# A local attention layer whose values are projected once per tile and come back from device memory as overlapping stretches of 64 keys

## The chip, the cores and the metric

The kernel runs on the 8 cores of one Trainium2 chip. Each core works on one of two sequences and on one quarter of its rows where the work can be split; every core does the layer of this document in full for its sequence. The metric is the device time of the slowest core in microseconds (us), as a median of several runs; lower is better.

## The reference

The network has twelve layers; the one at stake takes x of 512 tokens by 128 channels through six depths of local attention and a gated feed-forward network (FFN).

```python
def attn_layer(x, Wqkv, qs, ksc, Wo):
    q, k, v = jnp.split(x @ Wqkv, 3, -1)          # 16 heads of 64
    q = l2norm(q) * qs
    k = l2norm(k) * ksc
    q = q * cos * scale + rotate_half(q) * sin * scale
    k = k * cos * inv + rotate_half(k) * sin * inv
    out = local_attention(q, k, v)                # blocks of 32 queries, 64 keys
    return out @ Wo                               # the block before and the own one
...
for i in range(DEPTH):                            # 6
    x = attn_layer(shift_tokens(x), Wqkv[i], q_scale[i], k_scale[i], Wo[i]) + x
    x = ffn_layer(shift_tokens(x), ln_g[i], ln_b[i], W1[i], b1[i], W2[i], b2[i]) + x
```

In local_attention each block of 32 queries sees 64 keys, its own block and the one before, under a band mask, with a softmax over them.

## The kernel before

The layer is the function l1_ffn. It keeps x with the 128 channels on the partitions and 512 tokens along the row, and works in tiles of 128 tokens: four tiles for each of six depths, 24 steps. The engines run one software pipeline whose order is written out by hand, a list of calls for each engine. In step s the tile a = s is projected to queries and keys, b = s - 1 gets its heads turned and its scores, c = s - 2 applies its probabilities, and e = s - 3 runs its FFN. Counting semaphores tie the engines together.

Queries and keys: project (L1851) makes 1024 columns on TensorE in the PSUM banks 0 and 1; ScalarE squares them (make_square, L2035); VectorE multiplies with the rotary tables (take_rotations, L2156 to L2158) and sums the squares (sum_squares, L2163). GpSimd adds the two halves of the rotation and scales by the inverse lengths (L2260, L2255). turn_heads brings head channels onto the partitions, scores (L1911) multiplies blocks of 32 queries with 64 keys, 64 matmuls for a tile, after a mask matmul (L1905). VectorE takes the maximum and subtracts it (L2187, L2191), ScalarE takes the exponential (take_exp, L2084) between two loads of activation tables, VectorE sums and scales (L2138, L2144), turn_probs (L1926) turns the result and ScalarE copies it to turned.

Values are never projected. With W_v and W_o of a head multiplied into one 128x128 matrix for each head (value_products, L1863, twice in each depth, copied to Wvo), the kernel needs only x under the probabilities. turn_windows (L1871) turns the four overlapping stretches of 64 tokens of a tile to put tokens on the partitions, copy_windows copies them, and apply (L1939) multiplies each with the probabilities of all heads of one parity at once: 128 channels by 8 heads by 32 queries.

```python
mm = nc.tensor.matmul(core.bank(6 + odd)[:, BLK // 2 * (j % 2):...],
                      xwin[half, u % 2, j, :], turned[half, :, WIN * j:WIN * j + WIN], start=True, stop=True)
```

As a head then has 128 channels, y of one tile fills four banks; apply has two rounds, before and after the scores, with a copy (copy_y, L2079) behind each. project_out (L1949) sums 16 matmuls, one for each head, with Wvo. The FFN of tile e is centre, variance, spread_std, widen (L1975), gate on VectorE (L2181) and narrow (L1985); add_ffn (L2195) adds it to x. SP's queue carries only the weights of the next depth. A shift of one token is kept in xs.

Of the kernel before, what the change touches and what calls it, by code (L numbers as in the profile page):

```python
# [1741 lines left out]
def l1_ffn_weights(core, mem):  # L1742

    io = core.io
    D = lambda n, d: io["L1_ffn_" + n][d]
    base, gains = core.buffer(mem, [P, 2, TILES, 2, D64], "base"), core.buffer(mem, [P, 2, 2, 2, D64], "gains")
    Wqk, W1, W2, vec = (core.buffer(mem, [P, 2] + s, n) for s, n in (([2 * INNER], "Wqk"), ([2 * DI], "W1"), ([3, P], "W2"), ([9], "vec")))
    WvT, Wo = core.buffer(mem, [P, WC, P], "WvT"), core.buffer(mem, [P, WC, P], "Wo")
    for_tokens = lambda d: [(Wqk[:, d % 2], D("Wqk", d)), (gains[:, d % 2], D("gains", d).unsqueeze(0).broadcast_to([P, 2, 2, D64]))]
    for_values = lambda d: [(WvT, D("WvT", d)), (Wo, D("Wo", d))]  # L1750
    for_ffn = lambda d: [(W1[:, d % 2], D("W1", d)), (W2[:, d % 2], D("W2", d)), (vec[:, d % 2], D("vec", d))]
    core.fetch("l1f", core.consts(mem, "band") + [(base, io["c_xpos"])] + for_tokens(0) + for_values(0) + for_ffn(0))
    return base, gains, Wqk, WvT, Wo, W1, W2, vec, for_tokens, for_values, for_ffn


def l1_ffn(core):
# [7 lines left out]
    with ExitStack() as mem:  # L1764
        sb = lambda shape, name="work", dtype=F32: core.buffer(mem, shape, name, dtype)
        core.start_ahead()
        base, gains, Wqk, WvT, Wo, W1, W2, vec, for_tokens, for_values, for_ffn = core.weights("l1f", mem, l1_ffn_weights)
        core.need("l1f")
        band, ident, before = sb([P, 2, BLK], "band", BF16), sb([P, P], "ident", BF16), sb([P, N], "before")
        table, Wvo = sb([P, 2, 2, TILES, 2, D64], "table"), sb([P, 2, H16, P], "Wvo")  # L1770
# [4 lines left out]
        prob, turned, xwin, y = sb([P, INNER], "prob"), sb([P, WC, P], "turned"), sb([P, 2, PER_TILE, P], "windows"), sb([P, H16, P], "y")  # L1775
# [5 lines left out]
        with core.stage("cleared", "narrowed", "shifted") as (block, cleared, narrowed, shifted):  # L1781
# [13 lines left out]
            def _(act):  # L1795
# [7 lines left out]
        block, tokens_loaded, values_loaded, ffn_loaded, table_made, made, squared, rotated, summed, rooted, floored, inverted, added, scaled, \  # L1803
            heads_turned, heads_copied, product_made, product_copied_a, product_copied_v, windows_turned, windows_copied, scores_ready, max_found, \
            max_taken, probs_ready, probs_summed, sums_inverted, probs_scaled, probs_turned, probs_copied, y_done, y_copied_a, y_copied_b, projected, \
            middle_ready, middle_added, centred, centre_squared, held, var_done, std_rooted, std_inverted, spread, gained, normed, gate_done, up_done, \
            gelu_done, gated, ffn_done, x_added, x_shifted = stream.enter_context(core.stage(
                "tokens_loaded", "values_loaded", "ffn_loaded", "table_made", "made", "squared", "rotated", "summed", "rooted", "floored", "inverted",
                "added", "scaled", "heads_turned", "heads_copied", "product_made", "product_copied_act", "product_copied_dve", "windows_turned",
                "windows_copied", "scores_ready", "max_found", "max_taken", "probs_ready", "probs_summed", "sums_inverted", "probs_scaled",  # L1810
                "probs_turned", "probs_copied", "y_done", "y_copied_even", "y_copied_odd", "projected", "middle_ready", "middle_added", "centred",
# [11 lines left out]

        @block.sync
        def _(sp):
            for d in range(1, DEPTH):
                if d >= 2:
                    sp.wait_ge(made, 2 * TILES * (d - 1))
                    sp.wait_ge(table_made, 2 * d)
                for dst, src in for_tokens(d):  # L1830
                    sp.dma_start(dst, src).then_inc(tokens_loaded, 16)
                sp.wait_ge(product_made, 2 * d)
                for dst, src in for_values(d):
                    sp.dma_start(dst, src).then_inc(values_loaded, 16)
                if d >= 2:
                    sp.wait_ge(x_added, TILES * (d - 1))
                for dst, src in for_ffn(d):
                    sp.dma_start(dst, src).then_inc(ffn_loaded, 16)

        @block.tensor  # L1840
        def _(pe):
            def project(s, kind):
# [4 lines left out]
                if s or kind:  # L1847
                    pe.wait_ge(rotated, 2 * s + kind)
                for half in range(2):
                    first = INNER * kind + BLK * half  # L1850
                    mm = nc.tensor.matmul(core.bank(half), xs[:, depth(s) % 2, WIN + P * tile(s):WIN + P * tile(s) + P],  # L1851
                                          Wqk[:, depth(s) % 2, first:first + BLK], start=True, stop=True)
                mm.then_inc(made, 1)

            def value_products(d, r):
                if d and r == 0:
                    pe.wait_ge(values_loaded, 32 * d)
                if d or r:
                    pe.wait_ge(heads_copied, 4 * (TILES * d + r - SCORES) + 3)
                for i in range(4):  # L1860
                    for odd in range(2):
                        half = slice(D64 * odd, D64 * odd + D64)
                        mm = nc.tensor.matmul(core.bank(6 + odd)[:, P * i:P * i + P], WvT[half, 4 * r + i, :], Wo[half, 4 * r + i, :], start=True, stop=True)  # L1863
                mm.then_inc(product_made, 1)

            def turn_windows(u):
                pe.wait_ge(heads_copied, 4 * u + 4)
                for j in range(PER_TILE):
                    b = PER_TILE * tile(u) + j
                    for odd in range(2):  # L1870
                        mm = nc.tensor.matmul(core.bank(4)[LOOK * odd:LOOK * odd + LOOK, P * j:P * j + P], xs[:, depth(u) % 2, WIN * b:WIN * b + LOOK],  # L1871
                                              core.const["ident"], start=True, stop=True)
                mm.then_inc(windows_turned, 1)

            def turn_heads(u, i):
# [3 lines left out]
                if i == 0:  # L1879
                    if live(u - 1):  # L1880
                        pe.wait_ge(windows_copied, u)
                    if live(u - 3):
                        pe.wait_ge(x_added, u - 2)
                elif i == 1:
                    if live(u - 2):
                        pe.wait_ge(y_copied_a, 2 * u - 2)
                elif i == 2:
                    if live(u - 2):
                        pe.wait_ge(y_copied_b, 2 * u - 2)
                else:  # L1890
                    pe.wait_ge(heads_copied, 4 * u + 1)
# [23 lines left out]
            def turn_probs(u, i):  # L1915
                if i == 0:
                    pe.wait_ge(probs_scaled, u + 1)
                weights_made = live(u + VALUES) and tile(u + VALUES) < 2
                if weights_made:
                    pe.wait_ge(product_copied_v if i else product_copied_a, 2 * depth(u + VALUES) + tile(u + VALUES) + 1)  # L1920
                elif live(u + 1):
                    pe.wait_ge(heads_copied, 4 * (u + 1) + 2 + i)
                elif live(u - 1):
                    pe.wait_ge(y_copied_b if i else y_copied_a, 2 * u)
# [4 lines left out]
            def apply(u, r):  # L1929
                if r == 0:  # L1930
                    pe.wait_ge(probs_copied, 2 * u + 2)
                    pe.wait_ge(windows_copied, u + 1)
                else:
                    pe.wait_ge(y_copied_a, 2 * u + 1)
                    pe.wait_ge(y_copied_b, 2 * u + 1)
                for j in range(2 * r, 2 * r + 2):
                    for odd in range(2):
                        half = slice(D64 * odd, D64 * odd + D64)
                        mm = nc.tensor.matmul(core.bank(6 + odd)[:, BLK // 2 * (j % 2):BLK // 2 * (j % 2) + BLK // 2].rearrange("p (m q) -> p m q", m=WC),  # L1939
                                              xwin[half, u % 2, j, :], turned[half, :, WIN * j:WIN * j + WIN], start=True, stop=True)  # L1940
                mm.then_inc(y_done, 1)

            def project_out(u):
                if live(u - 1):
                    pe.wait_ge(gained, u)
                for odd in range(2):
                    pe.wait_ge(y_copied_b if odd else y_copied_a, 2 * u + 2)
                    for g in range(odd, H16, 2):
                        mm = nc.tensor.matmul(small(0), Wvo[:, depth(u) % 2, g, :], y[:, g, :], start=(g == 0), stop=(g == H16 - 1))  # L1949
# [16 lines left out]
            def widen(u):  # L1966
                if depth(u) and tile(u) == 0:
                    pe.wait_ge(ffn_loaded, 48 * depth(u))
# [19 lines left out]
            for s in range(STEPS + FFN):  # L1988
# [13 lines left out]
                if live(a):  # L2002
                    if tile(a) < 2:
                        value_products(depth(a), tile(a))
# [21 lines left out]
        def _(act):  # L2026
# [10 lines left out]
            def copy_products(d, r):  # L2037
                act.wait_ge(product_made, 2 * d + r + 1)
                nc.scalar.copy(Wvo[:, d % 2, 4 * r:4 * r + 4, :], four(6)).then_inc(product_copied_a, 1)
# [963 lines left out]
```

## Time and the profile before

| | us |
|---|---|
| median of 3 runs | 1542.7 (1537.04 to 1566.61) |
| the profiled execution, its own time | 1526.16 |
| its span on core 3, the slowest | 1524.4 |
| spans of the 8 cores | 1500.2 to 1524.4 |
| window of the layer on core 3 | 514 to 1070 |

The profiled execution is one further run; rows of the trace add up to its time, not to the median. An engine's busy time counts its instructions from start to end; TensorE's weight loads stand apart as PEld and overlap its matmuls as PE. An fp32 matmul shows as two loads and two passes, a transpose as one. A bracket at the end of a row tells how long the engine was idle ahead of it and what released it.

### The profile page before, as it was taken

Reading aid. Unit: us, or ns where it says so; the run is one execution under the profiler, and the core shown is the slowest. Engines: PE = TensorE matmul, PEld = TensorE weight load, DVE = VectorE, ACT = ScalarE, POOL = GpSimd, SP = SyncE. Lnnn points to the kernel's source line nnn. Section 1 sums busy time; section 2 is a strip of 40 time slices with the busy share of each in tenths; the row PEclk is TensorE's granted clock in tenths of the full one; section 3 lists DMA queues with packets and bytes.
Section 4 is the critical chain, followed back from the end, with each engine's and each line's share of the span. In section 5 each row is a group of like instructions: output and inputs, shape, how many; then the busy total and the mean of one; then the engine's idle time right before and its main releaser. Section 6 shows DMA issues by size and latency. Waiting matters only on the chain. (4 is left out here: it accounts for less than half of the span.)

```text
span 1524.4 us, 27005 instructions; the slowest of 8 cores (1500.2 to 1524.4 us)
## 1 busy us (share of the span) xinstructions
PE 1185.5 (78%) x9908; PEld 846.7 (56%) x9908; DVE 857.1 (56%) x1956; ACT 797.4 (52%) x1559; POOL 277.8 (18%) x195
## 2 busy tenths in 40 slices
PE   4796789974979678898898889988443888859864
PEld 2685565643546356666566666767321445626753
DVE  4432335644845378777777877783233984335342
ACT  3211332224857357777777777776322876515332
POOL 1220000000000253543445354430000000001010
PEclk8785679986989699999999999999655998869885
DMA  2000028001000011010101100000159303100000
GB/s 57 11 1 1 1 65 249 1 22 62 1 1 1 32 43 33 29 47 30 46 2 44 33 29 16 2 2 2 33 166 243 111 2 96 75 1 1 1 1 3
DMA packets 42132, 60.75 MB, mean 40 GB/s; under 512 B 7207, under 2 KB 33569, under 8 KB 40689
## 3 DMA queue, kind: packets, MB, share of 16 engines
q1 hardware_dynamic: 40769, 58.51, 13.1%
q8 instruction: 81, 1.33, 0.4%
q10 hardware_dynamic: 1232, 0.50, 0.2%
q14 instruction: 50, 0.41, 0.1%
HBM read 47.93 MB, written 11.08 MB: 39 GB/s over the span
## 5 line engine op out<-in xcount | busy, mean ns | idle before, releaser
L2260 POOL TENSOR_TENSOR rows<-rows,sined 128x1024 f32<-128x1024 f32 x48 | 113.0, 2354 | 217.5 <-DVE sined L2158 217.5
L210 ACT ACT_TABLE_LOAD x104 | 133.4, 1283 | 32.4 <-PEq L145 30.7
L1525 PE MATMUL ps<-work,prob 128*128 128x128 f32 (+1 forms) x768 | 124.3, 289 | 18.2 <-ACT prob L1563 10.3
L1525 PEld LDWEIGHTS ps<-work,prob 128*128 128x128 f32 (+1 forms) x768 | 98.2, 151 | 59.8 <-ACT prob L1563 35.8
L1851 PE MATMUL ps<-Wqk,shifted 128*128 128x512 f32 x192 | 99.2, 642 | 17.1 <-DVE sined L2158 13.9
L1589 DVE TENSOR_REDUCE top<-ps 128x1 f32<-128x512 f32 (+1 forms) x128 | 72.7, 580 | 62.3 <-PE ps L1516 62.1
L2255 POOL TENSOR_TENSOR rows<-rows,lengths 128x1024 f32<-128x1024 f32 x48 | 91.1, 1901 | 60.2 <-DVE lengths L2134 58.5
L1563 ACT ACTIVATE prob<-ps,top 128x154 f32<-128x154 f32 (+1 forms) x192 | 83.7, 495 | 21.3 <-DVE top L1589 20.8
L1949 PE MATMUL ps<-y,Wvo 128*128 128x128 f32 x768 | 91.4, 277 | 0.7 <-ACT y L2079 0.7
L1436 POOL MEMSET values<- 77x1024 f32 (+1 forms) x3 | 3.7, 1233 | 483.3 <-PEq L145 483.3
L1949 PEld LDWEIGHTS ps<-y,Wvo 128*128 128x128 f32 x768 | 87.6, 192 | 2.7 <-ACT y L2079 1.1
L1516 PE MATMUL ps<-keys,queries 72*128 72x512 bf16 x128 | 53.6, 429 | 44.5 <-DMA keys<-keys_parts 26.1
L1490 ACT COPY turned<-ps 128x512 f32<-128x512 f32 (+1 forms) x128 | 73.8, 578 | 22.8 <-PE ps L1525 22.4
L2079 ACT COPY y<-ps 128x512 f32<-128x512 f32 x96 | 51.6, 589 | 58.4 <-PE ps L1939 58.4
L2035 ACT ACTIVATE square<-ps 128x1024 f32<-128x1024 f32 x48 | 49.2, 1025 | 53.5 <-PE ps L1851 53.5
L2144 DVE TENSOR_TENSOR prob<-prob,sums 128x1024 f32<-128x1024 f32 x24 | 75.3, 3139 | 0.8
L2156 DVE TENSOR_TENSOR rows<-ps,table 128x1024 f32<-128x1024 f32 x48 | 58.5, 1220 | 27.1 <-ACT square L2035 27.1
L1894 PE MATMUL ps<-work,rows 128*128 128x128 f32 x384 | 55.7, 279 | 7.1 <-POOL rows L2255 5.8
L1280 ACT ACTIVATE gated<-ps 128x512 f32<-128x512 f32 x36 | 21.5, 597 | 74.0 <-PE ps L1237 74.0
L1851 PEld LDWEIGHTS ps<-Wqk,shifted 128*128 128x128 f32 x192 | 34.2, 198 | 46.7 <-issue 28.3
L1894 PEld LDWEIGHTS ps<-work,rows 128*128 128x128 f32 x384 | 44.2, 142 | 26.4 <-POOL rows L2255 10.1
L2163 DVE TENSOR_REDUCE lengths<-square 128x16 f32<-128x1024 f32 x48 | 57.9, 1206 | 0.0
(544 smaller groups left out, 2665.5 us busy)
## 6 DMA issues: line engine op xcount, KB each, us to landing
relative<-rows SPq DMA_DIRECT2D x32, 288.0 KB, 5.2
window<-relative SPq DMA_DIRECT2D x16, 512.0 KB, 6.9
Wqk<-in_L_ffn_Wqk SPq DMA_DIRECT2D x6, 1024.0 KB, 5.6
WvT<-in_L_ffn_WvT SPq DMA_DIRECT2D x6, 512.0 KB, 3.7
Wo<-in_L_ffn_Wo SPq DMA_DIRECT2D x6, 512.0 KB, 4.7
gate<-in_L_ffn_gate SPq DMA_DIRECT2D x9, 256.0 KB, 8.2
up<-in_L_ffn_up SPq DMA_DIRECT2D x9, 256.0 KB, 8.3
down<-in_L_ffn_down SPq DMA_DIRECT2D x9, 256.0 KB, 9.1
```

The costliest lines, as they stand in the source:

```text
L210: self.nc.scalar.activation(self.spare[:, self.tables - 1:self.tables], self.const["cols"][:, 0:1], func)
L1490: copy(turned[:, quad % 2, h % QUAD:h % QUAD + G, :, P * t:P * t + P], turned_at(i)).then_inc(done, 1)
L1525: mm = nc.tensor.transpose(turned_at(i)[:, g, k, :], prob[:, i % PR, g, a:a + m], core.const["ident"])
L1563: ins = nc.scalar.activation(prob[:, i % PR, g, :], src[:, g, :], ACT.Exp, bias=top[:, i % PR, g:g + 1])
L1589: nc.vector.reduce_max(best, score(i), AX, negate=True).then_inc(max_found, 1)
L1851: mm = nc.tensor.matmul(core.bank(half), xs[:, depth(s) % 2, WIN + P * tile(s):WIN + P * tile(s) + P], Wqk[:, depth(s) % 2, first:first + ...
L1894: mm = nc.tensor.transpose(core.bank(bank)[:, P * c:P * c + P], rows[:, (2 * u + side) % 4, P * (4 * part + c):P * (4 * part + c) + P], co ...
L1949: mm = nc.tensor.matmul(small(0), Wvo[:, depth(u) % 2, g, :], y[:, g, :], start=(g == 0), stop=(g == H16 - 1))
L2144: nc.vector.tensor_tensor(by_head(prob), by_head(prob), per_head(sums), ALU.mult).then_inc(probs_scaled, 1)
L2156: nc.vector.tensor_tensor(out, a, tab(0, 0, D64), ALU.mult)
L2255: nc.gpsimd.tensor_tensor(a, a, per_head(lengths[:, u % 2, kind, :]), ALU.mult).then_inc(scaled, 1)
L2260: nc.gpsimd.tensor_tensor(a, a, sined[:, kind, :], ALU.add).then_inc(added, 1)
```

## The change

The values get a projection of their own. Wqkv holds query, key and value columns, the value columns ordered by the parity of the heads. In step s, after the key projection and the apply of tile c, project_values makes the 1024 value columns of tile a in banks 0 and 1; copy_values brings them to SBUF with tokens on the partitions, and SP stores them to a scratch tensor in device memory, waits for that, and reads the four overlapping stretches of 64 tokens back in two transfers, one for each half of the partitions, to by_window. The scratch starts with 32 rows of zeros. The next query projection uses the same two banks and waits for the copy.

apply has one round, behind the windows and ahead of the scores: for each head pair, window, low or high half and parity, one matmul with 64x64 weights and 32 columns, 64 in a tile. y of one tile then fills two banks, and project_out has 8 matmuls with W_o itself. value_products, turn_windows and their copies go. W_o becomes one of the FFN's transfers and is double buffered. On VectorE the second sum of squares moves ahead of the gate and the inverted lengths ahead of the maximum; on ScalarE copy_y comes once, behind root_lengths, with copy_values behind it. SP's loop becomes one over steps, with the weights of the next depth issued at the first and the last tile of a depth. In the diff, cut to its core, the bodies of removed functions are left out; they stand in the kernel above.

```diff
-    WvT, Wo = core.buffer(mem, [P, WC, P], "WvT"), core.buffer(mem, [P, WC, P], "Wo")
...
+    Wo = core.buffer(mem, [P, 2, WC, P], "Wo")
+    for_tokens = lambda d: [(Wqkv[:, d % 2], D("Wqkv", d)), (gains[:, d % 2], D("gains", d).unsqueeze(0).broadcast_to([P, 2, 2, D64]))]
+    for_ffn = lambda d: [(Wo[:, d % 2], D("Wo", d)), (W1[:, d % 2], D("W1", d)), (W2[:, d % 2], D("W2", d)), (vec[:, d % 2], D("vec", d))]
...
+        values, by_window = sb([P, 2, INNER], "values"), sb([P, 2, PER_TILE, BLK], "by_window")
+        scratch = nc.dram_tensor("values_of_tokens", (WIN + S, INNER), F32, kind="Internal")
...
+        def of_windows(u, odd):
+
+            return (by_window[D64 * odd:D64 * odd + D64, u % 2],
+                    bass.AP(scratch, P * tile(u) * INNER + BLK * odd, [[INNER, LOOK], [WIN * INNER, PER_TILE], [1, BLK]]))
+
         @block.sync
         def _(sp):
-            for d in range(1, DEPTH):
...
+            sp.dma_start(scratch.ap()[0:WIN, :].rearrange("t c -> (t c)").rearrange("(p a b) -> p a b", p=P, a=WC), k[:, :, 0:WIN]).then_inc(edge_stored, 16)
+            sp.wait_ge(edge_stored, 16)
+            for s in range(STEPS):
+                d = depth(s) + 1
+                if tile(s) == 0 and d < DEPTH:
+                    if d >= 2:
+                        sp.wait_ge(values_made, TILES * (d - 1))
+                        sp.wait_ge(table_made, 2 * d)
+                    for dst, src in for_tokens(d):
+                        sp.dma_start(dst, src).then_inc(tokens_loaded, 16)
+                if tile(s) == TILES - 1 and d < DEPTH:
+                    if d >= 2:
+                        sp.wait_ge(x_added, TILES * (d - 1))
+                    for dst, src in for_ffn(d):
+                        sp.dma_start(dst, src).then_inc(ffn_loaded, 16)
+                sp.wait_ge(values_copied, s + 1)
+                if s >= 2:
+                    sp.wait_ge(windows_loaded, 32 * (s - 1))
+                sp.dma_start(scratch.ap()[WIN + P * tile(s):WIN + P * tile(s) + P, :], values[:, s % 2]).then_inc(values_stored, 16)
+                sp.wait_ge(values_stored, 16 * (s + 1))
+                if s >= 2:
+                    sp.wait_ge(y_done, s - 1)
+                for odd in range(2):
+                    dst, src = of_windows(s, odd)
+                    sp.dma_start(dst, src).then_inc(windows_loaded, 16)
...
-                if s or kind:
-                    pe.wait_ge(rotated, 2 * s + kind)
+                if kind:
+                    pe.wait_ge(rotated, 2 * s + 1)
+                elif s:
+                    pe.wait_ge(values_copied, s)
...
+            def project_values(s):
+                pe.wait_ge(rotated, 2 * s + 2)
+                for odd in range(2):
+                    first = 2 * INNER + BLK * odd
+                    mm = nc.tensor.matmul(core.bank(odd), xs[:, depth(s) % 2, WIN + P * tile(s):WIN + P * tile(s) + P],
+                                          Wqkv[:, depth(s) % 2, first:first + BLK], start=True, stop=True)
+                mm.then_inc(values_made, 1)
...
-            def apply(u, r):
...
+            def apply(u):
+                pe.wait_ge(probs_copied, 2 * u + 2)
+                pe.wait_ge(windows_loaded, 32 * (u + 1))
+                for i in range(4):
+                    for j in range(PER_TILE):
+                        for low in range(2):
+                            for odd in range(2):
+                                half, m = slice(D64 * odd, D64 * odd + D64), 4 * low + i
+                                mm = nc.tensor.matmul(core.bank(6 + odd)[D64 * low:D64 * low + D64, P * i + WIN * j:P * i + WIN * j + WIN],
+                                                      by_window[half, u % 2, j, D64 * m:D64 * m + D64], turned[half, m, WIN * j:WIN * j + WIN], start=True, stop=True)
                 mm.then_inc(y_done, 1)
 
             def project_out(u):
+                if depth(u) and tile(u) == 0:
+                    pe.wait_ge(ffn_loaded, 64 * depth(u))
...
+                    pe.wait_ge(y_copied, 2 * u + 1 + odd)
+                    for i in range(4 * odd, 4 * odd + 4):
+                        mm = nc.tensor.matmul(small(0), Wo[:, depth(u) % 2, i, :], y[:, i, :], start=(i == 0), stop=(i == WC - 1))
...
-                    pe.wait_ge(windows_copied, u + 3)
+                    pe.wait_ge(heads_copied, 4 * (u + 2) + 4)
...
                 if live(c):
-                    apply(c, 0)
+                    apply(c)
+                if live(a):
+                    project_values(a)
                 if live(b):
-                    turn_windows(b)
                     scores(b)
-                if live(c):
-                    apply(c, 1)
...
+            def copy_values(s):
+                if s >= 2:
+                    act.wait_ge(values_stored, 16 * (s - 1))
+                act.wait_ge(values_made, s + 1)
+                nc.scalar.copy(values[:, s % 2], made_in).then_inc(values_copied, 1)
...
                     root_lengths(a)
                 if live(c):
-                    copy_y(c, 1)
+                    copy_y(c)
+                if live(a):
+                    copy_values(a)
...
                     take_rotations(a, 1)
+                if live(a):
+                    sum_squares(a, 1)
                 if live(e):
                     gate(e)
                 if live(a):
-                    sum_squares(a, 1)
+                    invert_lengths(a)
                 if live(b):
                     take_max(b)
-                if live(a):
-                    invert_lengths(a)
```

## Rows read from the trace of the kernel before

**Rows 1.** The page's list of busy times: engine, us, share of the span, instructions.

```profile
PE 1185.5 (78%) x9908; PEld 846.7 (56%) x9908; DVE 857.1 (56%) x1956; ACT 797.4 (52%) x1559; POOL 277.8 (18%) x195
```

**Rows 2.** Window of the layer: length, busy per engine, clock, DMA.

```profile
514.00:1070.00 556.00, 476.85 (x6173) 354.90 (x6173) 405.38 (x584) 397.11 (x726) 235.64 (x148) 0.98 0.09 27
```

**Rows 3.** The projections by their line: least, median, longest ns; first and last start.

```profile
L1851 PE MATMUL ps<-Wqk,shifted x192: 592/592/1222, 514.7 to 1017.1; 128*128 128x512 f32 x192
```

**Rows 4.** Timeline of one step: start, length, engine, line, idle before.

```profile
880.01 1.88 PE L1851 MATMUL ps<-Wqk,shifted 128*128 128x512 f32 x4
...
881.93 1.03 ACT L2035 ACTIVATE square<-ps 128x1024 f32<-128x1024 f32 x1 [1.25 <-PE ps L1851]
...
884.73 0.68 DVE L2158 TENSOR_TENSOR sined<-ps,table 128x512 f32<-128x512 f32 x1
...
885.60 3.32 DVE L2144 TENSOR_TENSOR prob<-prob,sums 128x1024 f32<-128x1024 f32 x1
...
889.05 0.49 PE L1964 MATMUL ps<-work,std 128*128 128x128 f32 x2 [1.09 <-DVE std L2171]
...
891.88 1.13 PE L1939 MATMUL ps<-turned,windows 64*128 64x256 f32 x8
...
892.94 0.85 PEld L1871 LDWEIGHTS ps<-work,shifted 128*64 128x64 f32 x16 [0.33 <-issue]
...
893.23 0.85 DVE L2181 SCALAR_TENSOR_TENSOR prod<-ps,vec,gelu 128x128 f32<-128x128 f32 x3
...
894.23 0.59 PE L1905 MATMUL ps<-band,ident 128*128 128x512 bf16 x2 [0.19 <-DVE prod L2181]
...
894.75 1.48 PE L1911 MATMUL ps<-keys,queries 64*32 64x64 f32 x128
...
896.16 1.14 PE L1939 MATMUL ps<-turned,windows 64*128 64x256 f32 x8
...
901.72 1.88 PE L1851 MATMUL ps<-Wqk,shifted 128*128 128x512 f32 x4
```

**Rows 5.** Timeline of a step's end.

```profile
874.56 1.23 DVE L2187 TENSOR_REDUCE top<-ps 128x16 f32<-128x1024 f32 x1 [1.06 <-PE ps L1911]
...
875.52 0.94 PE L1985 MATMUL ps<-prod,W 128*128 128x128 f32 x6
...
876.37 3.81 PE L1949 MATMUL ps<-y,Wvo 128*128 128x128 f32 x32
876.49 0.35 DVE L2195 SCALAR_TENSOR_TENSOR work<-ps,vec,work 128x128 f32<-128x128 f32 x1 [0.23 <-PE ps L1985]
...
876.76 1.21 DVE L2191 TENSOR_TENSOR prob<-ps,top 128x1024 f32<-128x1024 f32 x1
...
878.13 1.04 ACT L2084 ACTIVATE prob<-prob 128x1024 f32<-128x1024 f32 x1
...
879.19 1.28 ACT L210 ACT_TABLE_LOAD   x1
...
880.48 0.20 ACT L210 ACTIVATE spare<-work 128x1 f32<-128x1 f32 x1
```

**Rows 6.** Timeline of the scores in one of three long steps.

```profile
739.03 1.29 PEld L1911 LDWEIGHTS ps<-keys,queries 64*32 64x32 f32 x125 [0.42 <-issue]
...
742.11 0.30 PE L1911 MATMUL ps<-keys,queries 64*32 64x64 f32 x4 [1.63 <-issue]
```

**Rows 7.** Timeline of TensorE at the layer's start and end.

```profile
528.89 3.41 PE L1851 MATMUL ps<-Wqk,shifted 128*128 128x512 f32 x4 [3.57 <-DVE sined L2158]
...
1057.33 1.63 PE L1939 MATMUL ps<-turned,windows 64*128 64x256 f32 x8
...
1060.23 1.13 PE L1939 MATMUL ps<-turned,windows 64*128 64x256 f32 x8 [1.27 <-ACT y L2079]
```

**Rows 8.** The page, DMA issues: KB each, median us to landing.

```profile
window<-relative SPq DMA_DIRECT2D x16, 512.0 KB, 6.9
Wqk<-in_L_ffn_Wqk SPq DMA_DIRECT2D x6, 1024.0 KB, 5.6
```

More of the change, by code:

```diff
@@ L1774, in l1_ffn @@
         lengths = sb([P, 2, 2, H16], "lengths")
-        prob, turned, xwin, y = sb([P, INNER], "prob"), sb([P, WC, P], "turned"), sb([P, 2, PER_TILE, P], "windows"), sb([P, H16, P], "y")
+        prob, turned, y = sb([P, INNER], "prob"), sb([P, WC, P], "turned"), sb([P, WC, P], "y")
         top, sums = sb([P, H16], "top"), sb([P, H16], "sums")
@@ L1851, in project @@
                     mm = nc.tensor.matmul(core.bank(half), xs[:, depth(s) % 2, WIN + P * tile(s):WIN + P * tile(s) + P],
-                                          Wqk[:, depth(s) % 2, first:first + BLK], start=True, stop=True)
+                                          Wqkv[:, depth(s) % 2, first:first + BLK], start=True, stop=True)
                 mm.then_inc(made, 1)
[L1855 to L1873, printed above, removed]
+            def project_values(s):
[3 more added lines that the diff above has]
+                    mm = nc.tensor.matmul(core.bank(odd), xs[:, depth(s) % 2, WIN + P * tile(s):WIN + P * tile(s) + P],
+                                          Wqkv[:, depth(s) % 2, first:first + BLK], start=True, stop=True)
+                mm.then_inc(values_made, 1)
             def turn_heads(u, i):
@@ L1917, in turn_probs @@
                     pe.wait_ge(probs_scaled, u + 1)
[L1918 to L1921, printed above, removed]
+                if live(u + 1):
                     pe.wait_ge(heads_copied, 4 * (u + 1) + 2 + i)
                 elif live(u - 1):
-                    pe.wait_ge(y_copied_b if i else y_copied_a, 2 * u)
+                    pe.wait_ge(y_copied, 2 * (u - 1) + 1 + i)
                 for c in range(4):
@@ L2074, in copy_probs, with copy_y @@
                 nc.scalar.copy(turned[:, 4 * i:4 * i + 4, :], four(6 + i)).then_inc(probs_copied, 1)
-            def copy_y(u, r):
-                act.wait_ge(y_done, 2 * u + r + 1)
-                for odd, done in ((0, y_copied_a), (1, y_copied_b)):
-                    nc.scalar.copy(y[:, odd::2, 2 * WIN * r:2 * WIN * r + 2 * WIN].rearrange("p m (j q) -> p j m q", j=2),
-                                   core.bank(6 + odd).rearrange("p (j m q) -> p j m q", j=2, m=WC)).then_inc(done, 1)
+            def copy_y(u):
+                act.wait_ge(y_done, u + 1)
+                for odd in range(2):
+                    nc.scalar.copy(y[:, 4 * odd:4 * odd + 4, :], four(6 + odd)).then_inc(y_copied, 1)
             def take_exp(u):
@@ L2217, in _ @@
                     invert_std(e)
-                if live(a) and tile(a) < 2:
-                    copy_products(depth(a), tile(a))
                 if live(e):
```

90 lines of the change are left out of this document (20 added, 70 removed).

## The prediction, made before the change was run

> **What bounds the kernel now.** I read the views from the whole to one step. The page's list of busy times [rows 1] shows no engine that is full: TensorE has 78% of the span, VectorE and ScalarE little over half, so no bound can be read from it. The change touches one layer, so next comes the window of that layer [rows 2]: 556 us of the 1524 us span, TensorE busy 477 us, VectorE 405, ScalarE 397, granted clock 0.98, DMA 27 GB/s. Three engines are busy for over 70% and none is full: what to look for is a loop through several engines, not a full engine.
>
> The projections' line [rows 3] gives the layer's beat: the 24 steps' projections run from 514.7 to 1017.1. The loop stands in the timeline of one step [rows 4]. The query projection starts at 880.01 and again at 901.72: a step is 21.71 us. Of the 19 intervals from the fifth step on, 16 keep this to within 0.3 us; three are about 2 us longer [rows 6]. Follow what starts right behind what it waited for. Projection (1.88), square on ScalarE at 881.93, rotations on VectorE, the last ending at 885.41, probabilities scaled on VectorE from 885.60 to 888.92. TensorE has meanwhile done all else it could and waited for that (1.09 us, the bracket on its row at 889.05). From there to 901.72 it runs without a wait but one of 0.19 us: apply, windows turned, mask, scores, second apply. The end of a step [rows 5] shows the rest: narrow at 875.52, output projection at 876.37 until the next query projection at 880.01, 3.64 us. So today the loop is ScalarE, VectorE, and then 12.7 us of TensorE. Beside its tail runs a second branch: maximum, subtraction, exponential, table load back to the square root. Its table load ends at 880.47, the square starts only at 881.93, so this branch has 1.4 us of slack now.
>
> **The change, part by part.** All offsets are from the query projection's start at 880.01.
>
> *Removed on TensorE's path.* Turning the windows: from 892.94 to the mask at 894.23, 1.29 us. The second apply: from 896.16 to narrow, 1.06 by the same pair of starts as the first (891.88 to 892.94). The output projection goes from 16 matmuls to 8: half of 3.64, 1.82 saved.
>
> *Added on that path.* The value projection is the same shape as the query's, 1.88. The apply becomes 64 matmuls of 64x64 weights and 32 columns, 128 loads and 128 passes as recorded (fp32 shows two for each matmul). No row has this shape. The nearest in count are the scores, also 128, of 64x32 weights and 64 columns: next start after 1.41 us [rows 4]. That is the lower bound. For the load, the nearest is the turning of windows, 16 loads of 64 columns in 0.85 us, 53 ns each. One after another, 128 of them are 6.8 us, the upper bound. The scores also show that loads of small tiles overlap: 125 in 1.29 us [rows 6] is 10 ns each. The new apply goes round four tiles (two halves of rows, two of columns), so I take 6.8/4 = 1.7 us and an estimated 0.4 for filling and emptying: 2.1 us, nearer to the scores' row than to the serial end, as the order of tiles alternates in both.
>
> *When the scores end.* Apply starts at 11.87 as now (its probabilities are copied by then). 11.87 + 2.1 + 1.88 + 0.52 (mask to scores, 894.23 to 894.75) + 1.41 = 17.78, against 16.15 now: 1.63 us later.
>
> *What is then late next.* TensorE would need only narrow (0.85), half an output projection (1.82) and the projection, so it would have the square's input ready at 17.78 + 0.85 + 1.82 + 1.88 = 22.33. But the second branch starts at the scores' end and does not shrink: maximum 1.23, the residual sum 0.27 (876.49 to 876.76), subtraction 1.21, exponential to table load 1.06 (878.13 to 879.19), table load to its trial 1.29 (to 880.48) [rows 5], and an estimated 0.25 for three hand-overs: together 5.31. The square starts at 17.78 + 5.31 = 23.09. Now it starts at 1.92 + 21.71 = 23.63. A step gets 0.54 us shorter, not the 1.3 that TensorE alone would give. Behind the square the loop is unchanged. For the 22 steps after the first two: 12 us.
>
> *First and last steps.* In steps 0 and 1 the next query projection no longer follows the rotations but the value copy: at the low clock of the ramp a projection takes 3.41 [rows 7], the copy 1.03 (the square has its shape), then about 3 us in step 1: 7 us lost. In the last two steps the output projection saves 2 x 1.82, the turned windows 1.29, and the last apply shrinks from 1057.33 to 1061.29 (second start plus 1.06) to 2.1, 1.9 saved: 7 us won. They cancel.
>
> *Value products* (eight matmuls in two of four steps, their two copies): removed, counted at nothing. They lie in front of the key projection, under the scaling of probabilities for which TensorE waits 1.09 us anyway. Copying windows and half of copying y leave ScalarE, a 1.03 copy comes: no path, as it all ends before the exponential's input at 20.5. Should that cover go, it would cost up to 1.0 a step.
>
> *Reordered on VectorE.* The sum of squares goes ahead of the gate. The gate ends at 14.08 now and 1.20 later in the new order, 15.28; the scores' mask waits for it, reached at 15.85. So it costs nothing, but is the floor: with the apply at 1.41 the mask would start at 15.4 and the scores end at 17.35, the square 0.97 us earlier than now, 21 us in all. The inverted lengths move ahead of the maximum. Their input (ScalarE's root, behind the gelu) is there by 15; the maximum, the add and the subtraction queue behind this wait, but need the scores at 17.8.
>
> *Added waits.* The query projection waits for the value copy (all of TensorE queues behind it): copied by 17, needed at 20.5. The value projection waits for the second rotation, done at 13.3, needed at 14.0. Narrow waits for head copies long done. The apply waits for the windows from device memory, the whole of TensorE behind it. SP stores 512 KB, waits, and issues two loads of 512 KB, each step, with the weight loads queued between. The trace has 5.6 us for a load of 1 MB and 6.9 us for 512 KB out of device memory [rows 8]. Store and loads one after another are 17 to 21 us. Made at 17 of step s, used at 11.87 of step s+2, there are 38 us. Covered; without the cover the excess would be paid on each step. SP's weights pass the same queue and are due three steps on. The output projection now waits for the FFN's weights a step earlier than they were needed: they start three steps ahead. The extra 24 x 1.5 MiB are 38 MB, 69 GB/s over the window beside its 27 GB/s at a DMA share of 0.09 [rows 2]: by that share about 0.3 of the transfer engines, none full. What it does to the other engines' memory reads no row shows; bounds: nothing, as the steps with 1 MB loads have the same 21.71, and 0.3 us a step (7 us).
>
> *A rule on weight loads.* The scores' row shows 125 loads in 1.29 us [rows 6]; if one of 32 columns takes half of 53 ns, that is more than two side by side. The Trainium skill's page "TensorE: Matmul & The Clock Gate" (section "The mechanism") says that a weight load runs beside matmuls in flight only where the row group differs. Taken strictly, the two row halves of the new apply would let two loads go side by side, and the step would be 1.16 us longer instead of 0.54 shorter (rival 1). The scores' row does not bear out that strict form, so the sum stays with four.
>
> **Rivals.**
> 1. *The weight loads overlap less.* If only the two row halves load side by side, the apply is 3.4 + 0.4 = 3.8 us, 1.7 more than I take: the step is 1.16 us longer than now, 22 steps, +26 us, 1569: slower than before. With serial loads, 7.2 us, +100. It decides as soon as the apply is above 2.6 us. For it: 64 columns load twice as long as the scores' 32, and there are four tiles for eight. Against: at 10 ns a load the scores hide more than two at a time, since half of 53 is already 27. This is what the skill's rule, above, would make of the kernel.
> 2. *TensorE starves of instructions.* In three neighbouring steps the scores stop before the last four matmuls for 1.6 to 2 us, put down to issue [rows 6]. The new apply is a second such burst. A pause of 2 us in every step would be 24 x 2, less the 6 paid now: +42, less 12, +30: 1573. Against: the slower apply gives time, and 21 of 24 bursts run through.
> 3. *TensorE alone decides.* If the exponential's branch were quicker than I read it, the step would be 17.78 + 2.67 = 20.45, 28 us won, 1515; with the fast apply 17.35 + 2.67, 37 us, 1506. Against: the table loads stand in the rows.
> 4. *The change doesn't do what it says:* the windows arrive late, or the transfers slow the rest. At 1 us a step +24 less 12, +12: 1555; at 3 us, +60.
>
> **How the numbers follow.** The profiled execution took 1526.2 us, its span 1524.4 and 1.8 around it, 1.1% below the median of the three timed runs (1537.0 to 1566.6). By its own time the sum gives 1514. The gain is in device work, so I take the same 12 us off the median: 1531, with 1521 to 1543 as the forecast's own range (apply 1.4 to 2.6 us). Chances: forecast 0.58, less overlap 0.18 (a third of it over 2%), starved 0.09, TensorE alone 0.08, late windows 0.07. Two per cent is 31 us, about what a measurement of this kernel can tell from no change: faster by more 0.06 (most of rival 3), slower by more 0.16, within it 0.78. The range, 1508 to 1570, leaves out rival 2's end, serial loads, the worst transfers and the best of rival 3, some 0.2.
>
> **What would show it.** Right: steps of 21.2 us; the apply's next start after about 2.1 us; TensorE idle ahead of the key projection, and the square waiting for the table load behind the exponential, with no gap on ScalarE there; the windows landing a step ahead. Wrong: an apply over 2.6 us, gaps named issue in the bursts, the apply's wait put down to a DMA, or the square still released by the projection.

## The result, and the profile after

| | before | after | ratio, 95% interval |
|---|---|---|---|
| five runs each, median us | 1540.2 | 1523.6 | 0.9913 [0.9888, 0.9938] |
| a second series (15 and 8 runs) | 1546.1 | 1534.4 | 0.9935 [0.991, 0.9959] |
| profiled run, us | 1526.2 | 1522.4 | |

The change makes the kernel 0.65 to 0.87% faster, 10 to 13 us by the ratios, where 12 were forecast. Some runs were disturbed; the ratios leave them out, the medians don't.

The two profiled runs differ by only 3.7 us. The layer's own times, read from the eight cores' traces, say why:

| mean of 8 cores, us | first square of the layer at | layer, from there to the end of its last output projection | median step from the fifth on | first two steps | query square of the last tile to that end |
|---|---|---|---|---|---|
| before | 517.2 | 545.9 | 21.71 | 32.0 | 52.9 |
| after | 525.7 | 535.9 | 20.95 | 36.3 | 50.5 |
| after, a second profile | 535.7 | 536.6 | 20.95 | 36.7 | 49.8 |

The layer is 9.3 to 10.0 us shorter. That the work ahead of it ended later is no part of the change: the three kernels below that are variants of the kernel before reach the layer at 535.1 to 536.0, so before's profiled run was a quick one there.

The page's busy list and the window of the layer, after (columns as in [rows 1, 2]):

```profile
PE 1162.9 (76%) x11732; PEld 814.6 (54%) x11732; DVE 862.3 (57%) x1944; ACT 777.6 (51%) x1499; POOL 277.5 (18%) x195
```

```profile
514.00:1070.00 556.00, 454.79 (x8025) 327.27 (x8023) 412.45 (x577) 381.11 (x676) 235.79 (x151) 0.93 0.35 95
```

TensorE is busy for 22 us less there with 1850 more matmul records, and the DMA share rose from 0.09 to 0.35, as worked out (0.3). The timeline of one step on core 4, to hold against [rows 4, 5]:

```profile
791.09 1.96 PEld L1939 LDWEIGHTS ps<-turned,by_window 64*64 64x64 f32 x128 [0.15 <-issue]
791.09 2.07 PE L1939 MATMUL ps<-turned,by_window 64*64 64x32 f32 x128
...
793.09 1.98 PE L1879 MATMUL ps<-Wqkv,shifted 128*128 128x512 f32 x4
...
794.91 0.59 PE L1910 MATMUL ps<-band,ident 128*128 128x512 bf16 x2
...
795.43 1.49 PE L1916 MATMUL ps<-keys,queries 64*32 64x64 f32 x128
795.46 1.90 POOL L2238 TENSOR_TENSOR rows<-rows,lengths 128x1024 f32<-128x1024 f32 x1 [0.51 <-DVE lengths L2123]
...
796.85 0.94 PE L1985 MATMUL ps<-prod,W 128*128 128x128 f32 x6
796.96 1.22 DVE L2172 TENSOR_REDUCE top<-ps 128x16 f32<-128x1024 f32 x1 [1.58 <-PE ps L1916]
...
797.62 1.95 PE L1951 MATMUL ps<-y,Wo 128*128 128x128 f32 x16
...
798.36 1.21 DVE L2176 TENSOR_TENSOR prob<-ps,top 128x1024 f32<-128x1024 f32 x1
798.50 0.28 POOL L2251 COPY shifted<-work 64x128 f32<-64x128 f32 x1 [1.15 <-DVE work L2180]
...
799.41 1.88 PE L1871 MATMUL ps<-Wqkv,shifted 128*128 128x512 f32 x4
799.60 1.06 ACT L2078 ACTIVATE prob<-prob 128x1024 f32<-128x1024 f32 x1 [1.91 <-DVE prob L2176]
...
800.68 1.28 ACT L210 ACT_TABLE_LOAD   x1
...
801.98 0.20 ACT L210 ACTIVATE spare<-work 128x1 f32<-128x1 f32 x1
...
802.08 1.01 ACT L2032 ACTIVATE square<-ps 128x1024 f32<-128x1024 f32 x1
```

Look at the last rows: the projection is done at 801.29, yet the square starts at 802.08, right behind the table load's trial (the small activation that follows each load) and with no bracket. ScalarE did not wait for it; ScalarE was late, by 0.79 us. In [rows 4] the same instruction has a bracket, 1.25 us for the projection. The page's DMA issues (KB each, median us to landing) show the new transfers no longer than assumed (5.6 to 6.9 us):

```profile
by_window<-values_of_tokens SPq DMA_DIRECT2D x48, 512.0 KB, 6.9
values_of_tokens<-values SPq DMA_DIRECT2D x24, 512.0 KB, 3.7
```

No wait of the apply in any step names a DMA.

### The profile page after: what moved, and what is told of

Its sections match the earlier page's. It is cut to its first block and busy times, and to the rows that moved or that the text cites. A ratio compares the mean times of both kernels' runs of the same rounds, so it can differ in the third digit from the quotient of the medians.

```text
span 1520.6 us, 30684 instructions; the slowest of 8 cores (1507.6 to 1520.6 us)
## 1 busy us (share of the span) xinstructions
PE 1162.9 (76%) x11732; PEld 814.6 (54%) x11732; DVE 862.3 (57%) x1944; ACT 777.6 (51%) x1499; POOL 277.5 (18%) x195
## 3 DMA queue, kind: packets, MB, share of 16 engines
q1 hardware_dynamic: 57457, 96.40, 22.5%
## 5 line engine op out<-in xcount | busy, mean ns | idle before, releaser
L210 ACT ACT_TABLE_LOAD x104 | 133.4, 1283 | 31.8 <-PEq L145 30.1
L1871 PE MATMUL ps<-Wqkv,shifted 128*128 128x512 f32 x192 | 101.0, 651 | 22.7 <-DVE sined L2147 18.3
L1871 PEld LDWEIGHTS ps<-Wqkv,shifted 128*128 128x128 f32 x192 | 34.3, 199 | 53.2 <-issue 28.1
L2172 DVE TENSOR_REDUCE top<-ps 128x16 f32<-128x1024 f32 x24 | 29.4, 1225 | 51.0 <-PE ps L1916 51.0
L1879 PE MATMUL ps<-Wqkv,shifted 128*128 128x512 f32 x96 | 50.8, 654 | 7.1 <-DVE sined L2147 7.1
L1563 ACT ACTIVATE prob<-masked,top 128x512 f32<-128x512 f32 x64 | 46.2, 722 | 15.3 <-DVE top L1600 15.3
```

The lines of the kernel that those rows point to most:

```text
L210: self.nc.scalar.activation(self.spare[:, self.tables - 1:self.tables], self.const["cols"][:, 0:1], func)
L1563: ins = nc.scalar.activation(prob[:, i % PR, g, :], src[:, g, :], ACT.Exp, bias=top[:, i % PR, g:g + 1])
```

## The experiments

The edits are cut to their core; counters and waits that had to follow are left out.

**The changed kernel once more** (`after_again`, no edit).

> The changed kernel once more, for a second profile beside the runs below. If the layer's gain is steady, its steps are 20.9 us again (21.7 before) and the layer some 10 us shorter than before's 545.9; if the 8.5 us that the profiled run showed ahead of the layer (517.2 to 525.7 us at the layer's first square) belong to the change, they return; if they are a matter of that one run's clock, they do not.

Steps 20.95, layer 536.6, its start at 535.7: the layer's gain returns, the start does not hang on the change.

**Which branch ends a step** (`e1_table_later`, and the same edit before as `e2_table_later_before`).

```diff
                     take_exp(b)
-                    core.bring_table(ACT.Sqrt)
...
                 if live(e):
+                    core.bring_table(ACT.Sqrt)
                     root_std(e)
```

> The changed kernel with the Sqrt table load taken from behind the exponential and put just ahead of the variance's root. Theory (the branch maximum, subtraction, exponential, table load sets the step): the exponential ends 1.42 us ahead of the square, the projection 0.73, so the square comes 0.7 us earlier and the step falls from 20.9 to about 20.25, 22 times 0.67 = 15 us off. Rival (TensorE's path already sets the step, the table load only looks late): step unchanged, 20.9. Second rival (the load costs as much in its new place): unchanged or longer, with ScalarE's key copies or the Gelu table late.

> The same edit in the kernel before. Theory: there the square is released by the projection, 1.4 us after the table load is done, so nothing comes of it: steps of 21.7, time within 4 us. Rival (the table load already set the step before): 0.7 to 1.3 us a step, 15 to 28 us off.

In e1 the median step is 20.2, the layer 520.6 us, the time 1517.3: ratio 0.9824 [0.9796, 0.9851] against the kernel before. Its ScalarE, core 4:

```profile
801.57 1.06 ACT L2078 ACTIVATE prob<-prob 128x1024 f32<-128x1024 f32 x1 [1.91 <-DVE prob L2176]
803.29 1.02 ACT L2032 ACTIVATE square<-ps 128x1024 f32<-128x1024 f32 x1 [0.66 <-PE ps L1871]
```

The square waits for the projection again, 0.66 us. In e2 the step stays 21.71 (layer 547.9), and the freed time is only a longer wait in front of the square:

```profile
806.49 1.04 ACT L2084 ACTIVATE prob<-prob 128x1024 f32<-128x1024 f32 x1
810.29 1.02 ACT L2035 ACTIVATE square<-ps 128x1024 f32<-128x1024 f32 x1 [2.76 <-PE ps L1851]
```

So the change did turn the end of a step from TensorE to ScalarE, and the table load that was free before costs 0.75 us a step after. The Trainium skill, page "ScalarE: Activation LUTs", section "What ACT_TABLE_LOAD costs", has 1283 ns for a load and some 1380 ns of draining with it. The 1.28 agree; the draining shows in no row here, as the load starts 0.02 us behind the exponential and the trial 0.02 us behind the load.

**One part alone, in the kernel before** (`e6_half_projection_before`).

```diff
-                    for g in range(odd, H16, 2):
+                    for g in range(odd, H16 // 2, 2):
```

> The kernel before with one part of the change alone: the output projection goes over 8 of its 16 products (the other 8 heads are left out). That takes 1.82 us off TensorE at the end of a step. Theory (two paths end at the square; the other, behind the exponential, has 1.4 us of slack): steps fall by 1.4, not 1.8, to 20.3 us, 31 us off in 22 steps. Rival (TensorE alone decides): 19.9. Second rival (the projection's half was hidden): 21.7.

Steps of 20.87 us, not 20.3 (ratio 0.9882 [0.9844, 0.9919]). The query projection had a new wait:

```profile
839.13 2.02 PE L1949 MATMUL ps<-y,Wvo 128*128 128x128 f32 x16
841.83 1.98 PE L1851 MATMUL ps<-Wqk,shifted 128*128 128x512 f32 x4 [0.68 <-POOL shifted L2270]
```

and GpSimd, which copies the shifted tokens behind its scaling, which waits for the inverted lengths:

```profile
839.10 1.90 POOL L2255 TENSOR_TENSOR rows<-rows,lengths 128x1024 f32<-128x1024 f32 x1 [2.29 <-DVE lengths L2134]
841.14 0.28 POOL L2268 COPY shifted<-work 64x128 f32<-64x128 f32 x1
841.48 0.29 POOL L2270 COPY shifted<-work 64x127 f32<-64x127 f32 x1
```

A third path: maximum, inverted lengths, scaling, two copies, query projection. From the maximum's end to the projection's start it took 3.28 us. In the kernel before, the copies ended at 879.01, 1.0 us ahead of the projection at 880.01 [rows 4]:

```profile
876.34 1.90 POOL L2255 TENSOR_TENSOR rows<-rows,lengths 128x1024 f32<-128x1024 f32 x1 [2.29 <-DVE lengths L2134]
878.72 0.29 POOL L2270 COPY shifted<-work 64x128 f32<-64x128 f32 x1
```

**The same path in the changed kernel** (`e10_old_vector_order`).

```diff
+                if live(e):
+                    gate(e)
                 if live(a):
                     sum_squares(a, 1)
-                if live(e):
-                    gate(e)
-                if live(a):
-                    invert_lengths(a)
                 if live(b):
                     take_max(b)
+                if live(a):
+                    invert_lengths(a)
```

> The changed kernel with VectorE's old order: gate ahead of the second sum of squares, inverted lengths behind the maximum. The prediction counted this reordering at nothing: then steps stay at 20.9 us. Theory (a third path, seen in e6 and e8: inverted lengths, GpSimd's scaling and its two shifting copies, which the next query projection waits for, 3.28 us after the maximum's end): with the maximum ending 17.02 us after the square, the projection starts at 20.3 in place of 18.3 and the square comes at 22.2; steps of 22.2 us, 28 us more than the changed kernel, and slower than before (21.7).

Steps of 22.5 us, layer 564.9, ratio 1.0128 [1.0089, 1.0167]: slower than before. TensorE, GpSimd and VectorE, core 7:

```profile
817.33 1.95 PE L1951 MATMUL ps<-y,Wo 128*128 128x128 f32 x16
821.16 1.98 PE L1871 MATMUL ps<-Wqkv,shifted 128*128 128x512 f32 x4 [1.89 <-POOL shifted L2253]
```

```profile
818.44 1.90 POOL L2238 TENSOR_TENSOR rows<-rows,lengths 128x1024 f32<-128x1024 f32 x1 [3.78 <-DVE lengths L2123]
```

```profile
816.66 1.23 DVE L2172 TENSOR_REDUCE top<-ps 128x16 f32<-128x1024 f32 x1 [2.53 <-PE ps L1916]
...
818.01 0.35 DVE L2123 RECIPROCAL lengths<-lengths 128x32 f32<-128x32 f32 x1
```

The scaling starts at 795.46 in the step of the changed kernel shown above, 1.5 us ahead of the maximum; here it follows the maximum. e10 undoes both moves of VectorE's order at once; the wait names the one of the inverted lengths.

**How weight loads overlap** (`e3_rows_alternate`, `e4_columns_alternate`): the loops of the apply, i, j, low (column half), odd (row half) from outer to inner, in two other orders (the four loop heads on one line):

```diff
-for i in range(4): for j in range(PER_TILE): for low in range(2): for odd in range(2):
+for low in range(2): for i in range(4): for j in range(PER_TILE): for odd in range(2):
```

```diff
-for i in range(4): for j in range(PER_TILE): for low in range(2): for odd in range(2):
+for odd in range(2): for i in range(4): for j in range(PER_TILE): for low in range(2):
```

> The changed kernel with the 64 matmuls of the apply in another order: neighbours alternate between the two halves of rows but stay in one half of columns. Theory of four tiles (loads of all four go side by side, 53 ns each alone): only two at a time are left, the apply takes 3.4 to 3.8 us in place of 2.07, the scores end 1.5 us later and so does the step, 20.9 to about 22.4, +33 us. Rival (only the row half counts for the overlap): 2.07 as now, no change. Third (the apply goes at a fixed pace of 16 ns a load, whatever the tiles): 2.07, no change.

> The changed kernel with the apply's matmuls in a third order: neighbours alternate between the two halves of columns and stay in one half of rows. With the rows alternating alone the apply took 3.72 us, with all four tiles in turn 2.07. Theory (four tiles load independently, columns as well as rows): two tiles at a time again, 3.5 to 3.9 us, steps of 22.6. Rival (a load goes beside others only where the row half differs): loads one after another, 128 times 53 ns = 6.8 us, steps of 25.6.

The apply, first in e3, then in e4:

```profile
790.50 3.72 PE L1939 MATMUL ps<-turned,by_window 64*64 64x32 f32 x128
```

```profile
801.47 3.99 PE L1939 MATMUL ps<-turned,by_window 64*64 64x32 f32 x128
805.39 3.35 PE L1879 MATMUL ps<-Wqkv,shifted 128*128 128x512 f32 x4
```

Two tiles at a time, by rows or by columns, cost the same: 3.72 us in both orders at a granted clock of 1.00, which 181 of 192 applies had in e3 and 106 in e4. The 3.99 above was taken at 0.92. Four in turn cost 2.07. Steps are 22.6 and 24.3 us. e4's extra is mostly the projection behind the apply, here 3.35 in place of 1.98: in that stretch the granted clock was 0.57, so that most of it ran at 1.2 GHz, after 0.92 in the apply, during which TensorE was busy for 4.00 of 4.00 us (windows of core 7).

```profile
801.40:805.40 4.00, 4.00 (x131) 3.87 (x129) 3.99 (x8) 2.11 (x5) 2.36 (x1) 0.92 0.01 4
805.40:808.60 3.20, 3.20 (x7) 1.32 (x6) 0.35 (x1) 1.08 (x2) 1.90 (x1) 0.57 0.02 5
```

The same two stretches of e3 have 1.00 with TensorE as busy (core 3):

```profile
790.50:794.20 3.70, 3.70 (x130) 3.66 (x129) 3.70 (x8) 2.03 (x5) 2.19 (x1) 1.00 0.02 4
794.20:796.00 1.80, 1.80 (x7) 0.75 (x6) 0.55 (x2) 1.07 (x2) 1.29 (x2) 1.00 0.06 9
```

That projection took over 2.1 us in 137 of e4's 192 steps and in none of e3's; why the clock fell in one order and not in the other stays open.

**The transfers** (`e5_no_transfers`; SP, from the third step on).

```diff
+                if s >= 2:
+                    sp.wait_ge(y_done, s - 1)
+                    continue
                 sp.wait_ge(values_copied, s + 1)
```

> The changed kernel with the store and the two loads issued in the first two steps of the layer only; from the third step on the apply reads what lies in its buffers, so those values are left out. Theory (the transfers are covered and slow nothing): steps of 20.9 as now, time within 4 us. Rival (1.5 MiB a step slow the engines or the instruction fetch): steps 0.1 to 0.3 us shorter, or the pauses, now 10 us a core beyond the median step against 6.4 before, back at 6.

Steps 20.92, layer 533.1, ratio 0.992 [0.989, 0.995]: no difference in time to the changed kernel. Its layer is 2.8 and 3.5 us shorter than in the two profiles of that kernel; no more hangs on the 38 MB of transfers.

**The value products** (`e7_no_value_products_before`).

```diff
-                    if tile(a) < 2:
+                    if tile(a) < 2 and depth(a) == 0:
```

> The kernel before with the value products of the first depth only, used at every depth; those of the others are left out. The prediction counts their removal at nothing, as they lie ahead of the key projection where TensorE waits for the scaled probabilities anyway: steps of 21.7, layer 546 us, time within 4 us. Rival (they held up the steps in which they stand, two of four): some 1 us in 10 steps, 10 us off.

Layer 546.8, steps 21.71, ratio 1.0036 [1.0007, 1.0064]: nothing to gain there, as predicted.

**Attempts at a faster version.** `e8_early_values` has the table load later, VectorE's old order, and the value projection ahead of the key's:

```diff
                 if live(a):
+                    project_values(a)
                     project(a, 1)
...
                     apply(c)
-                if live(a):
-                    project_values(a)
```

> The changed kernel with the Sqrt table load later, the values projected in TensorE's idle time ahead of the key projection (into the scores' two banks, copied ahead of the key's square), and the gate ahead of the sum of squares again. Theory: 1.98 us leave TensorE's path between apply and scores; ScalarE gets 1.03 us ahead of the copy of the probabilities, where it has 0.3 to spare, so the apply starts some 0.75 later; the step falls from 20.2 (table load later alone) to about 19.2, the time to some 1495 us. Rival (the value projection lay beside other waits anyway, or ScalarE's queue takes the whole of it back): 20.2.

`e13_early_values_gate_first` differs from it in one place of VectorE's order, `e14_early_values_gate_second` from e13 in another:

```diff
                     sum_squares(a, 1)
+                if live(a):
+                    invert_lengths(a)
                 if live(b):
                     take_max(b)
-                if live(a):
-                    invert_lengths(a)
```

```diff
-                if live(e):
-                    gate(e)
                 if live(a):
                     sum_squares(a, 1)
+                if live(e):
+                    gate(e)
```

> As e8, but with the inverted lengths ahead of the maximum, so that the third path is as short as in the changed kernel. If the third path was all that held e8 up: steps of 19.2 us, 1495 us. Theory: apply and scores, 512 instructions for TensorE with nothing slow between them, outrun its supply of instructions, as in e8, which stalled 46 us a core in and behind the scores: 1 to 2 us in most steps, median steps of 20 to 21 us, no better than the table load moved alone (20.2).

> As e13, but the gate stays behind the second sum of squares, as in the changed kernel, so that TensorE waits about 1 us for it between apply and scores. The scores start at 13.8 us after the square in place of 14.3, and the step is 19.7 us if nothing stalls. Theory (the supply of instructions catches up in a wait): stalls in the scores in fewer steps than e13, and a median step of 19.7 to 20.2. Rival (stalls go by the number of instructions in a step's time): as many as in e13.

All three lost: 1572.2 us (ratio 1.0193 [1.0164, 1.0222]), 1543.2 (0.9996 [0.9964, 1.0027]) and 1570.6 (1.0176 [1.0159, 1.0192]). The median step of e13 is 20.9 to 21.0 us, though single steps are down to 19.5. The reason is in TensorE's waits put down to issue, for which the profile shows no releaser; here e13, core 6, window 510 to 1070 (us in total, times, longest):

```profile
PE ps L1918 <- issue: 26.1, 19, 3.0
...
PE ps L1953 <- issue: 15.8, 4, 4.4
PE ps L1989 <- issue: 8.6, 2, 4.7
```

and a step of it:

```profile
818.33 1.17 PE L1918 MATMUL ps<-keys,queries 64*32 64x64 f32 x93
821.15 0.57 PE L1918 MATMUL ps<-keys,queries 64*32 64x64 f32 x35 [1.65 <-issue]
```

Summed over the layer, mean of eight cores, the waits put down to issue are:

| before | after | e1 | e3 | e4 | e5 | e10 | e8 | e13 | e14 |
|---|---|---|---|---|---|---|---|---|---|
| 5.2 | 7.3 | 9.4 | 0.2 | 0.5 | 6.4 | 11.5 | 57.7 | 50.4 | 57.6 |

With the slow apply of e3 and e4 they vanish; with the value projection gone from between apply and scores they are 50 us and more. Some 9 us in e10 and 7 in e8 are another thing: they stand ahead of the query projection in four or five steps a core, end 0.10 us behind GpSimd's copies, last up to 2.0 us, and so belong to the third path.

The trace's transfers show what ends the others. Besides the kernel's own there are packets of 16384 bytes in a queue that the page names instruction (e13, core 6, same window: queue, packets, MB, share of the DMA engines):

```profile
q8 instruction: 63, 1.03, 0.8%
```

That is one packet for some 250 of TensorE's records (loads and matmuls). Of the waits put down to issue 98% in the changed kernel, 89% in e13 (98% of their time) and all in e14 ended 1.15 to 1.75 us after such a packet had landed; a moment taken at random lies so behind a packet in 6 to 7%. The wait of 1.65 us above ended at 821.15; its packet had moved from 818.55 to 819.89. From a packet's first byte to the end of the wait it mostly took 2.3 to 3.0 us, and the apply's 256 records run in 2.07. So TensorE waits there for its instructions. Why it gets no further ahead of need stays open.

That a gap lets the supply catch up is only half borne out: in e14 TensorE waits 1.2 us for the gate between the two, and stalls half as often as in e13 (20 times a core to 36) but as long in all. The waits for the gate, 22 to 28 us a core, come on top, and so e14 is slower than e13. The best version measured is e1.

## Why the prediction was right, and where it wasn't

*The step.* Its terms from the apply's start to the square, as predicted and as the rows above have them: apply 2.1 and 2.00 to the next start, value projection 1.88 and 1.82, mask to scores 0.52 and 0.52, scores 1.41 and 1.42, scores' end to square 5.31 and 5.23. Together 11.22 and 10.99. So the step lost 0.76 us where 0.54 were forecast. The second branch ends it, as forecast; e1 and e2 show that, and rival 3 (TensorE alone) falls: its case needed e1's edit. The slack of that branch before was 1.25 us and not 1.4, as the trial behind the table load belongs to it; the sum does not use it.

*The four tiles.* Shown. The lower and the upper bound were far apart, and 6.8/4 + 0.4 met 2.07. By the rule of the Trainium skill's page "TensorE: Matmul & The Clock Gate", section "The mechanism", a weight load runs beside matmuls in flight only where the row group differs, so e4, in which neighbours share their rows, should load one at a time. At 3.72 for 128 loads it takes 29 ns each, as e3 does and under the 53 that the sum had for one alone, and with both halves alternating 16. The measurement decides: column halves overlap too. An order with one tile at a time was not run, so the 53 ns stay an estimate for this shape.

*Reordered on VectorE: "So it costs nothing".* That the move itself costs nothing holds; that nothing hangs on it was taken for granted, and this step failed. The working asked what queues behind the moved instructions on VectorE, but not who waits for the inverted lengths: GpSimd's scaling, its copies behind that, and the next query projection. Before, this third path ended 1.0 us ahead of the projection, hidden behind 16 matmuls. With later scores and a shorter output projection it would have set the step at 22.5 us (e10). The reordering is worth 1.6 us a step, 28 to 29 us of the layer; without it the change makes the kernel slower. That the forecast came out is luck here: the kernel had the reordering, and the working did not see the need.

*First and last steps.* Predicted +7 and −7. Measured +4.3 and +4.7 for the first two steps, −2.4 and −3.1 behind the last tile's square: mis-sized on both sides, and about 2 us short of cancelling.

*Stalls.* Rival 2 was not met, but it took a part: the time of steps beyond their median grew from 6.4 to 10.0 and 10.9 us a core. Only about 2 us of that growth are waits put down to issue (5.2 to 7.3); the rest was not traced. So 21 steps at 0.76 (16 us), less some 4 for long steps and 2 for the ends, leave the 10 that the layer gained. The forecast's 12 is near that because the step was undersized by nearly as much as the rest was oversized. With 1.8 us of value projection between apply and scores the burst starved little (7.3 us, and 9.4 in e1); e13, where that projection stands elsewhere, has 50.4.

*Covers.* The windows' transfers (e5) and the value products (e7) cost what was said, nothing that could be told in the time. A tile's store and loads took 11.9 us together, at most 14.6, and not 17 to 21. The added waits had no experiment; in the trace the value copy holds TensorE once, for 1.1 us, and the windows never.

## What to carry to other kernels

When an instruction is moved or a path shortened, follow its result through every engine to the next step of the loop, not only the queue it stands in: here the slowest of three paths changed twice within 2 us. A table load or a copy that costs nothing behind one bound is the first thing to move once another bound is reached. Look at what lies between two bursts of small matmuls before filling an idle gap elsewhere with it: taking it away can cost more than the gap was worth (e13 beside e1).

## What the runs showed of the hardware

Weight loads of 64x64 tiles go side by side across column halves as well as row halves: 16 ns a load with four tiles in turn, 29 with two of either kind. TensorE can outrun the packets that bring its instructions: with apply and scores next to each other it waited some 50 to 58 us for them in a layer of 542 to 576 us, up to 6.7 us at a time in e13; with an apply of 3.7 us in place of 2.07 (e3) it waited 0.2 us in all.
